# Attention's first value conversion and output pass, and its last sums, in another order

## What was changed

In the first pair ScalarE converts both value banks one behind the other, ahead of the fourth exponentials, and VectorE makes both low parts ahead of the fourth scores. TensorE does the first half of the second slot's output pass (6 of its 12 matmuls) ahead of the third transposes. At the end of attention the last three sums on VectorE move ahead of feed-forward work: the third last one ahead of the statistics, the second last one ahead of the norms, the last one right behind them. The third and fourth hidden products of the first token tile go to the two PSUM banks of the output passes.

```diff
--- before.py
+++ after.py
@@ -94,7 +94,8 @@
 
     out = [two(0, 0, ("x", 0)), two(0, 0, ("x", 1)), two(0, 0, ("t", 0))]
     out += [two(0, 0, ("sel", 0, k)) for k in range(4)]
-    out += [two(0, 0, ("h", 0, k)) for k in range(4)]
+    out += [two(0, 0, ("h", 0, k)) for k in range(2)]
+    out += [(("h", 0, 2), 7), (("h", 0, 3), 6)]
     out += [(("sel", 1, k), 2 + k % 2) for k in range(4)]
     for j in range(PAIRS):
         if j == 0:
@@ -929,10 +930,9 @@
                     exps(2)
                 if d < DUOS:
                     chi(d, 0)
+                    chi(d, 1)
                 if d == 0:
                     exps(3)
-                if d < DUOS:
-                    chi(d, 1)
                 if d + 1 < DUOS:
                     probs_t(d + 1)
                 if d + 2 < DUOS:
@@ -1301,16 +1301,16 @@
                     .then_inc(dve_o, 1)
 
             dve.wait_ge(act_gate, 1)
-            for d in range(DUOS + 3):
-                if 0 <= 2 * d - 3 < SLOTS:
+            for d in range(DUOS + 2):
+                if 0 <= 2 * d - 3 < SLOTS - 3:
                     add_wo(2 * d - 3)
                 if d == 0:
                     scores(2)
                 if d < DUOS:
                     clo(d, 0)
                 if d == 0:
+                    clo(0, 1)
                     scores(3)
-                    clo(0, 1)
                     probs(2)
                     probs(3)
                 if d + 2 < DUOS:
@@ -1320,7 +1320,7 @@
                 if d + 2 < DUOS:
                     scores(2 * d + 5)
                     probs(2 * d + 4)
-                if 0 <= 2 * d - 2 < SLOTS:
+                if 0 <= 2 * d - 2 < SLOTS - 2:
                     add_wo(2 * d - 2)
                 if d + 2 < DUOS:
                     probs(2 * d + 5)
@@ -1337,13 +1337,15 @@
                 if d == DUOS - 6:
                     f_norm((0, 1))
                 if d == DUOS - 1:
+                    add_wo(SLOTS - 3)
                     f_stats((2, 3))
                     for k in range(4):
                         block_max(0, k)
                     mark_max(0)
-                    f_norm((2,))
+                    add_wo(SLOTS - 2)
+                    f_norm((2, 3))
+                    add_wo(SLOTS - 1)
                 if d == DUOS:
-                    f_norm((3,))
                     block_rank(0)
                     first_max(0)
                     pick_h(0, 0)
@@ -1655,6 +1657,8 @@
                     scores(d + 2)
                 if d == 0:
                     project_out(0, range(HG))
+                if d == 1:
+                    project_out(1, range(0, HG // 2))
                 if d + 1 < DUOS:
                     probs_t(d + 1)
                 if d > 1:
@@ -1662,7 +1666,7 @@
                 if d == DUOS - 1:
                     low_rank(0)
                 if d:
-                    project_out(2 * d - 1, range(HG))
+                    project_out(2 * d - 1, range(HG // 2 if d == 1 else 0, HG))
                 if d == DUOS - 2:
                     f_transpose_x(0)
                     f_transpose_x(1)
```

## The computation

```python
# x [32, 64, 512], ctx [32, 64, 512], 32 heads of 128, bias [32, 32, 64, 64], mask of keys
q = (layernorm(x) @ Wq); k = ctx @ Wk; v = ctx @ Wv           # each [2048, 4096]
score = q . k / sqrt(128) + bias, masked keys at -inf
attn = softmax(score) . v                                     # masked rows give 0
x = x + tanh(g_xattn) * (attn @ Wo)
# feed-forward: blocks of 32 of 1792 hidden units, one unit of each block is taken
n = layernorm(x)
inter = n @ c1_w.T @ c2_w.T                                   # rank 16
idx = first argmax of each of the 56 blocks of inter
h = relu(n @ w1[idx].T)
x = x + tanh(g_ffn) * (h @ w2t[idx])
```

## The kernel as it stood

| | |
|---|---|
| time, median of 3 runs | 1898.65 us (1897.91 to 1899.12) |
| profiled execution, its own time | 1899.45 us |
| its span | 1897.7 us |
| TensorE matmul busy | 1853.6 us (98%) |
| VectorE busy | 1095.4 us (58%) |
| ScalarE busy | 698.7 us (37%) |
| GpSimd busy | 958.0 us (50%) |
| waits of TensorE for `attn_t_lo`, for `attn_sum` | 5.2 us, 7.2 us, each once |

### One profiled run, no edit

How to read it: one execution, slowest core, us unless ns; L and a number is a source line. 1 busy time by engine, 2 the same in 40 slices (tenths; PEclk the granted TensorE clock), 3 DMA queues, 4 the chain that set the end, 5 groups by cost and what they waited for, 6 DMA issues and landing times. The chain is left out here.

```text
span 1897.7 us, 37889 instructions
## 1 busy us (share of the span) xinstructions
PE 1853.6 (98%) x15304; PEld 1594.9 (84%) x15304; DVE 1095.4 (58%) x1748; ACT 698.7 (37%) x1773; POOL 958.0 (50%) x762
## 2 busy tenths in 40 slices
PE   8999999999999999999989999999999889999999
PEld 7899988799998888888868888888888668888887
DVE  5333466333355455334357777877777877777673
ACT  4233333322233333333345555555555432222221
POOL 5666688766668788778723232323323432111110
PEclk9999999999999999999999999999999999999999
DMA  5555665644455554467679998799985430000000
GB/s 178 168 179 170 194 207 187 200 161 152 144 184 188 189 189 166 166 225 244 200 232 319 294 254 249 221 319 307 253 263 144 131 122 23 23 23 27 25 17 17
DMA packets 185597, 329.88 MB, mean 174 GB/s; under 512 B 11856, under 2 KB 118480, under 8 KB 176464
## 3 DMA queue, kind: packets, MB, share of 16 engines
q1 hardware_dynamic: 185424, 327.47, 54.9%
HBM read 214.17 MB, written 113.25 MB: 173 GB/s over the span
## 5 line engine op out<-in xcount | busy, mean ns | idle before, releaser
L1409 PE MATMUL bank<-tokens_hi,wkq_hi 128*128 128x512 f32 x888 | 347.1, 391 | 4.9 <-DVE tokens_lo L1014 3.3
L1410 PE MATMUL bank<-tokens_lo,wkq_hi 128*128 128x512 f32 x888 | 345.8, 389 | 0.0
L1411 PE MATMUL bank<-tokens_hi,wkq_lo 128*128 128x512 f32 x888 | 345.8, 389 | 0.0
L685 POOL TENSOR_TENSOR wkq_lo<-raw_wkq,wkq_hi 128x768 fp32r<-128x768 f32 x126 | 284.1, 2274 | 122.0 <-ACT wkq_hi L791 121.7
L1409 PE MATMUL bank<-wv_s_hi,tokens_hi 128*128 128x256 f32 x896 | 255.6, 285 | 4.1 <-POOL wv_s_lo L685 4.1
L1410 PE MATMUL bank<-wv_s_lo,tokens_hi 128*128 128x256 f32 x896 | 254.8, 284 | 0.0
L1411 PE MATMUL bank<-wv_s_hi,tokens_lo 128*128 128x256 f32 x896 | 254.7, 284 | 0.0
L1409 PE MATMUL bank<-wo_hi,attn_t_hi 128*128 128x512 f32 x512 | 207.6, 405 | 12.3 <-DVE attn_sum L1208 7.2
L1411 PE MATMUL bank<-wo_hi,attn_t_lo 128*128 128x512 f32 x512 | 201.4, 393 | 0.0
L1409 PEld LDWEIGHTS bank<-tokens_hi,wkq_hi 128*128 128x128 f32 x888 | 166.7, 188 | 40.7 <-issue 4.7
L1410 PE MATMUL bank<-wo_lo,attn_t_hi 128*128 128x512 f32 x512 | 200.9, 392 | 0.0
(11 more groups left out here) (145 smaller groups left out, 3729.1 us busy)
## 6 DMA issues: line engine op xcount, KB each, us to landing
k_t<-c SPq DMA_DIRECT2D x128, 256.0 KB, 2.4
v_by_head<-c SPq DMA_DIRECT2D x128, 256.0 KB, 2.2
q_t<-c SPq DMA_DIRECT2D x128, 256.0 KB, 2.4
kt<-k_t SPq DMA_DIRECT2D x16, 2048.0 KB, 8.9
qt<-q_t SPq DMA_DIRECT2D x16, 2048.0 KB, 13.8
v<-v_by_head SPq DMA_DIRECT2D x64, 512.0 KB, 11.2
raw_wkq<-in_wk SPq DMA_DIRECT2D x32, 512.0 KB, 4.0
raw_wv<-in_wv SPq DMA_DIRECT2D x16, 1024.0 KB, 5.6
```

The lines of the kernel that those rows point to most:

```text
L685: pool.tensor_tensor(lo, job_raw(r)[:, a:b, :], hi.bitcast(F32), ALU.subtract)\
L1409: pe.matmul(o, a[0], b[0], start=first_mm, stop=False, skip_group_check=not grouped)
L1410: pe.matmul(o, a[0], b[1], start=False, stop=False, skip_group_check=not grouped)
L1411: return pe.matmul(o, a[1], b[0], start=False, stop=last_mm, skip_group_check=not grouped)
```

## Expected

TensorE, busy 98% of the span, was taken to set the time, so only its idle or slow-clock time at the two edited places could be won: 1898.65 - 3 - 4 = 1891.6 us, range 1887.0 to 1895.3.

## Measured

The kernel needs nearly the same time, 0.32% less.

The changed kernel takes 1892.51 us (median of 9 runs, 1890.46 to 1895.63) against 1898.08 us of the kernel before in the same comparison (1895.66 to 1900.24). The ratio is 0.9968 (95% interval 0.9960 to 0.9977): 5.6 us by the medians, 6.1 us by the ratio.

The account below looks back on a forecast made before the run.

Parts of the forecast that it names:

- 3 from attention's start: Attention's start: earlier value bank conversion, early matmuls and perhaps a faster clock, less late loads, put at -3 us.
- 4 from its end: Attention's end: TensorE's wait for one sum and its slow matmuls go, about 9 us, of which some 4 remain.
- The conversion that stood behind exponentials: Attention's start: ScalarE converts the second value bank at 968.9 instead of 971.80, so the first output pass starts 2.8 us sooner.
- The clock: Attention's start: if TensorE's wait no longer halves the clock, up to 2 us more is won.
- The loads of the second group of heads land late and may take 1 us back.: Attention's start: late loads for the second group of heads may take back 1 us of the gain.
- The six early matmuls: Second output pass: they delay the third transposes, otherwise free to come up to 1.4 us later, and save as much afterwards.
- VectorE's own chain is then the limit: Attention's end: the rank reduction follows the same work plus two moved sums and comes perhaps 1 us earlier.
- What brings the 3.6 us of the end: Behind the rank reduction: two sums of 1.4 us and a wait of 1.8 us for transposed tokens fall away.
- The strongest way to the other side: Attention's end: GpSimd stretches the moved sums, rank reduction 4 us later; with early matmuls at half clock, near 1901 us.

## Looking back

### Why the forecast of 1891.6 us held, and which of its steps did not

The forecast was 7 us less, 3 from attention's start and 4 from its end; measured are 5.6 us by the medians (1898.08 to 1892.51 us, ratio 0.9968), inside the range of 1887.0 to 1895.3.

The main cause is in two parts, each run alone. With the end's edits alone the kernel took 1894.76 us (ratio 0.9984, so 3.0 us less), with the start's alone 1895.33 us (0.9988, 2.3 us less). In the traces the end's part shortens the stage from the first selector product to a late one from 96.9 to 93.3 us, and the start's part the stretch from the first to the sixth transposes of probabilities by 1.6 us in the profiled execution of the changed kernel and by 2.3 to 2.6 us in three other kernels that have it. The total came near partly by luck: for the end's 4 us I reckoned only with the moved sums, and with the sums moved alone 0.5 us of that stage's 3.6 were won.

- **The conversion that stood behind exponentials.** Right in its mechanism. TensorE's wait of 5.18 us became 2.32, and the first output pass began 5.09 us behind the first transposes instead of 7.96, 2.9 us sooner where 2.8 were forecast.
- **The clock.** I allowed up to 2 us for a clock that is no longer halved. The 7 and 20 matmuls that I set side by side are not alike: TensorE was busy for only 2.75 us of the window with 7. The pass itself gives the price: its 12 matmuls took 5.12 us before, at clock 0.50, and 2.90 us in the changed kernel's profiled execution, at 1.00. These 2.2 us and the 2.9 us of the wait are the 5.0 us by which the third transposes came sooner there (it fell later in that trace, to 0.72 from 984 to 990 us, behind the wait for the queries). But after the same wait of 2.32 us the clock fell in four other kernels and stayed up in one. With the start's part alone (0.57) the pass took 4.40 us and the third transposes came 3.6 us sooner instead of 5.0. In the three of the four that kept the old order of loads, these 1.4 us were gone at the sixth transposes, since the loads came last. The Trainium skill, "TensorE: Matmul & The Clock Gate", section "What's actually happening", says that the window in which activity is judged is free-running and not tied to the kernel; by that rule the same program can meet the clock at either level, and the traces agree: equal waits of 2.32 us, granted clocks of 0.57 and 1.00.
- **"The loads of the second group of heads land late and may take 1 us back."** Right in kind, and its size depends on the execution. Before, queries had landed 3.9 us and the bias 3.2 us ahead of the instructions that read them; the new pace met them. Where the clock fell they took back 1.0 to 1.3 us of 3.6 to 3.7 (three kernels), about what I had put down. Where it stayed up, in the changed kernel's trace, they took 3.4 of 5.0 us: TensorE waited 2.63 us for the queries, VectorE 4.16 us for the bias, and the bias had landed 1 us later too. In the four traces with the start's part, its second pass in two halves, whose loads stood in their old order, the sixth transposes came 14.9 us behind the landing of the bias every time (38.66 - 23.71 = 14.95, 14.93, 14.93, 14.90); in the two without the start's part that distance is 17.6 and 16.8 us, so there the bias does not set the pace. With 1 MB of output weights moved behind these loads, the waits for loads were gone and the start kept 3.4 us, against 2.3 to 2.6 in the three traces with the same fallen clock. That kernel took 1891.24 us, 1.3 us under the changed one, which its interval does not tell from nothing.
- **The six early matmuls.** Forecast as a delay of the third transposes that is given back behind them. There was no delay: without them the third transposes came at the same 13.25 us behind the first, after a wait of 1.67 us, which the six matmuls only fill. Without them the kernel took 1892.87 us against 1892.51, no difference that was measured.
- **"VectorE's own chain is then the limit."** Right, and the reason why 9 us saved on TensorE (the wait of 7.17 us and the slow matmuls behind it) show as 3.6. The last output pass no longer waits, yet the rank reduction starts 18.91 us behind the first selector product where it was 19.18, 0.27 us sooner (1 us was forecast), and the first hidden units are picked after 23.22 instead of 23.36 us. I counted two moved sums ahead of the rank reduction; two of the three had stood there before, and now all three do. The last two took 0.68 + 2.94 and 0.67 + 2.07 us there. The second instruction of each, which takes 0.75 us undisturbed, ran longer while GpSimd worked, and the first, which reads PSUM, kept its 0.67 us. The norms shared that fate: they took 2.49 and 0.53 us before, 0.54 and 3.72 us now. The Trainium skill, "SBUF — State Buffer", section "SBUF: two separate sides", says that a VectorE operation with two inputs in SBUF and a GpSimd operation that reads SBUF lock each other out for a whole instruction; the traces agree: with both inputs in SBUF the instruction took up to 4.01 us before the change, and with one in PSUM 0.69 at most.
- **What brings the 3.6 us of the end.** Here a step of the forecast was missing. I put them down to two sums of 1.4 us and a wait for transposed tokens of 1.8 us that fall away behind the first pick. The trace before shows one sum there, of two instructions and 1.4 us together, and the wait; 3.2 us is nearly all of the 3.35 us by which the second picks moved up to the first ones. But I never spoke of the third and fourth hidden products' new banks. With all sums moved but those two products in their old banks the kernel took 1895.84 us (ratio 0.9983), and the last stage 96.5 us, 0.5 less than before. TensorE's wait for the sum had only become one of 4.6 us for the first pick, which frees the old bank; the product behind it ran at clock 0.50, and VectorE then stood 2.6 us for it. In the changed kernel these products are done in time that TensorE would otherwise spend waiting, and VectorE's second picks follow the first without a gap, at 26.80 instead of 30.29 us behind the first selector. The sums' move is needed for it, since the new banks are free only once the last sum is done: with that sum put 4 us later TensorE waited 2.30 us for it ahead of the third product.
- **The strongest way to the other side** was that GpSimd's long operations stretch the moved sums and the rank reduction comes 4 us late. The stretching came, 2.2 and 1.3 us of it, but the same instructions had been stretched ahead of the rank reduction before (4.01 and 2.11 us, 4.6 us too long together), and it was not late.

Three things stay open. How the end's 3.6 us divide between banks and sums is not known, as the banks without the moved sums were not tried. Whether the full clock is worth something once the loads are out of the way isn't known either, as the clock fell in the one trace that has them later. And the stretch in the middle of attention, unchanged, differs by up to 2.7 us between executions; what starts its small waits was not followed up.

### What to carry to other kernels

Before counting a wait as won, look at how long ahead of its reader the next load lands. Here the second group's loads had 3 to 4 us to spare, and a start faster by 3.6 to 5.0 us met them: 1.0 to 3.4 us were lost again. Loads that are not yet needed can be put behind them.

When a wait on the busiest engine goes, ask which buffer the work behind it needs: here, with the sums moved alone, TensorE ran into the next wait, 4.6 us for the bank of a product not yet picked. With two free banks for these products as well the stage was some 3 us shorter.

To compare parts of two traces, cut them at marks that both have and compare lengths; a difference in a stretch that the change doesn't touch shows how much the comparison can be off (up to 2.7 us here). And before two traces are compared at one place, see that the clock was at the same level in both.

### What the runs showed of the hardware that I had not expected

After the same instructions and the same wait of 2.32 us TensorE's clock stayed at full rate in two kernels and was at half for a part of the output pass that follows in four (0.57 to 0.72 over four microseconds). A single trace can't say whether a short wait costs the clock.

A VectorE instruction of 0.75 us took 2.07 us next to GpSimd's work both ahead of the rank reduction and 4 us later behind it: GpSimd was busy in both places, so moving it from one to the other didn't free it.
